# Causal attention of a small language-model tower: one head at a time, or two heads side by side on the halves of TensorE

### What is the reference?

```python
def _L0_attn_ref(x, W_in, b_in, W_out, b_out):
    qkv = (x @ W_in + b_in).reshape(B, L, H, 3 * Dk)
    q, k, v = jnp.split(qkv, 3, axis=-1)
    attn = jnp.einsum('bihd,bjhd->bijh', q, k) * Dk ** (-0.5)
    attn = attn * mask - NEG * (1.0 - mask)          # lower triangle
    attn = jax.nn.softmax(attn, axis=2)
    res = jnp.einsum('bijh,bjhd->bihd', attn, v).reshape(B, L, H * Dk)
    return res @ W_out + b_out + x                   # added to h outside
```

### Which lines change?

The work goes by pairs of heads of one sequence (8 units `u`). Head 0 of a pair lies on partitions 0 to 63, head 1 on 64 to 127, for queries and for keys, high and low parts in tensors of their own; the moves by DMA go away. A score is the sum of three products of 64 rows and a fourth with ones that adds the negated maximum; the two heads' multiplications are issued one after the other on the two row halves, into different banks (st 0 to 3). The approximate rows are queries high times keys high alone, both heads likewise, into sm 0 and 1. The masks are multiplications of 64 rows and 64 columns. In `weigh` the values are stationary (128x64) and the probabilities move, up to 512 columns; the two heads write the two partition halves of one bank. The result comes out transposed, so the transposes before the output projection go away. GpSimd adds the probabilities of a pair over the key tiles; four multiplications with ones (32 columns each) sum that over the partitions; ScalarE copies, VectorE takes the reciprocals (128x512 in two parts), eight DMAs spread them to the layout of the result, and GpSimd multiplies. The loops over heads are unrolled. Here `mask_tables` and `diag8` are constants from the host, and the layout of `w_qk` goes by pairs.

```diff
-VW = 96
-MAX_AT = 64
-MAX_END = MAX_AT + TB
+UNITS = B * H // 2
...
-POOL_CONSTS = 12
+POOL_CONSTS = 4
...
+P_RING = 6
+SUMS = 11
...
+def max_tiles():
+
+    return [[(0, 0, P, 0), (1, 0, 2 * P, 2 * P)], [(2, 0, 3 * P, 0)], [(3, 0, HALF, 0)], [(4, 0, HALF, 0)],
+            [(4, 1, P, 0), (5, 1, 2 * P, 2 * P)], [(5, 0, HALF, 0)], [(6, 0, HALF, 0)], [(6, 1, 3 * P, 0)],
+            [(7, 0, HALF, 0)], [(7, 1, HALF, 0)]]
...
+def score_tiles():
...
+    for half in range(2):
+        out += [[(half, i, min(HALF, HALF * (half + 1) - P * i), 0)] for i in range(4 * half + 2)]
+        out += [[(half, 4 * half + 2, 2 * P, 0), (half, 4 * half + 3, P, 3 * P)]]
...
+        st, sm, pv = bank[0:4], bank[4:6], bank[6:8]
+        heads = (slice(0, DK), slice(DK, P))
...
+            def spread_reciprocals(u):
+
+                sp.wait_ge(rec_ready, 2 * u + 2)
+                if u:
+                    sp.wait_ge(normalised, u)
+                else:
+                    sp.wait_ge(base_ready, 1)
+                for x in range(2):
+                    for half in range(2):
+                        for k in range(2):
+                            rows, first = slice(DK * x + 32 * k, DK * x + 32 * (k + 1)), 32 * (2 * x + half)
+                            sp.dma_start(rec_rows[rows, HALF * half:HALF * (half + 1)], rec[first:first + 32, :]).then_inc(rec_spread, 16)
...
+            def start_sum(u, t, half, width):
+
+                pool.wait_ge(probs_ready, probs_until(u * ST + t + 1))
+                if half == 0 and u:
+                    pool.wait_ge(den_done, u)
+                two = [probs[(u * ST + t - 1 + k) % P_RING] for k in range(2)]
+                if width < HALF:
+                    pool.tensor_copy(acc[:, :, half, 0:HALF - width], two[0][:, :, 0:HALF - width]).then_inc(summed, 1)
+                pool.tensor_tensor(acc[:, :, half, HALF - width:], two[0][:, :, HALF - width:], two[1][:, :, 0:width], ALU.add).then_inc(summed, 1)
+
+            def add_sum(u, t):
+
+                pool.wait_ge(probs_ready, probs_until(u * ST + t + 1))
+                for n, (half, i, width, at) in enumerate(s_tiles[t]):
+                    pool.wait_ge(summed, u * SUMS + sums_until[t] - len(s_tiles[t]) + n)
+                    pool.tensor_tensor(acc[:, :, half, HALF - width:], acc[:, :, half, HALF - width:], probs[(u * ST + t) % P_RING][:, :, at:at + width], ALU.add).then_inc(summed, 1)
+
+            def normalise_heads(u):
+
+                pool.wait_ge(rec_spread, (u + 1) * 8 * 16)
+                for half in range(2):
+                    pool.wait_ge(o_copied[half], u + 1)
+                to = o_t[u // 4][u % 4]
+                pool.tensor_tensor(to, to, rec_rows, ALU.mult).then_inc(normalised, 1)
+
+            for u in range(UNITS):
+                if u + 2 < UNITS:
+                    split_heads(u + 2)
+                start_sum(u, 1, 0, 3 * P)
+                add_sum(u, 2)
+                start_sum(u, 4, 1, HALF)
+                add_sum(u, 5)
+                if u:
+                    normalise_heads(u - 1)
+                for t in range(6, ST):
+                    add_sum(u, t)
+            normalise_heads(UNITS - 1)
...
+            def exponentials(u, t):
+
+                tile = u * ST + t
+                if tile >= P_RING:
+                    act.wait_ge(weighed, tile - P_RING + 1)
+                    act.wait_ge(summed, summed_until(tile - P_RING))
+                act.wait_ge(scores_done, tile + 1)
+                for x in range(2):
+                    for half, i, width, at in s_tiles[t]:
+                        act.activation(probs[tile % P_RING][:, x, at:at + width], st[2 * (t % 2) + x][:, at:at + width], ACT.Exp, scale=DK ** -0.5).then_inc(probs_ready, 1)
...
+            for u in range(UNITS):
+                exponentials(u, 0)
+                exponentials(u, 1)
+                if u:
+                    copy_heads(u - 1, 1)
+                    copy_sums(u - 1)
+                for t in range(2, 6):
+                    exponentials(u, t)
+                copy_heads(u, 0)
+                for t in range(6, ST):
+                    exponentials(u, t)
+                if u + 2 < UNITS:
+                    for c in range(2):
+                        queries_keys(u + 2, c)
...
+            for u in range(UNITS):
+                for m in range(MT):
+                    if u + 1 < UNITS:
+                        maxima(u + 1, m)
+                    if u and m in (3, 5):
+                        reciprocals(u - 1, m // 5)
+                if u + 1 < UNITS:
+                    join_maxima(u + 1)
+                    max_rows(u + 1)
+                if u + 2 < UNITS:
+                    for c in range(2):
+                        low_parts(u + 2, c)
...
+            def score_rows(u, m):
+
+                if m:
+                    pe.wait_ge(rows_used, rows_until(u, m))
...
+                for j, c, width, at in m_tiles[m]:
+                    on_diag, cols = j // 4 == c, max(width, FAST)
+                    for x in range(2):
+                        mm = pe.matmul(sm[x][:, at:at + cols], q_hi[u % 2][heads[x], P * j:P * (j + 1)], k_hi[u % 2][heads[x], HALF * c:HALF * c + cols], start=True, stop=not on_diag)
+                    if on_diag:
+                        for r in range(2):
+                            first = at + width - P + DK * r
+                            for x in range(2):
+                                mm = pe.matmul(sm[x][:, first:first + DK], ahead[r][heads[x], :], ident_b[heads[x], :], start=False, stop=r == 1)
...
+            def scores(u, t):
+
+                tile = u * ST + t
+                if t == 0:
+                    pe.wait_ge(max_row_ready, u + 1)
...
+                if tile >= 2:
+                    pe.wait_ge(probs_ready, probs_until(tile - 1))
+                if t == 1 and 2 <= u + 1 < UNITS:
+                    pe.wait_ge(qk_low, 4 * u + 8)
+                high_q, low_q, high_k, low_k = q_hi[u % 2], q_lo[u % 2], k_hi[u % 2], k_lo[u % 2]
+                for half, i, width, at in s_tiles[t]:
+                    before, on_diag, end = max(FAST - width, 0), i >= 4 * half, HALF * (half + 1)
+                    keys, queries = slice(P * i, P * (i + 1)), slice(end - width - before, end)
+                    to = [st[2 * (t % 2) + x] for x in range(2)]
+                    for x in range(2):
+                        pe.matmul(to[x][:, at - before:at + width], high_k[heads[x], keys], low_q[heads[x], queries], start=True, stop=False)
+                    for x in range(2):
+                        pe.matmul(to[x][:, at - before:at + width], low_k[heads[x], keys], high_q[heads[x], queries], start=False, stop=False)
+                    for x in range(2):
+                        pe.matmul(to[x][:, at - before:at + width], high_k[heads[x], keys], high_q[heads[x], queries], start=False, stop=False)
+                    for x in range(2):
+                        mm = pe.matmul(to[x][:, at - before:at + width], ones_r[heads[x], :], max_row[heads[x], queries], start=False, stop=not on_diag)
+                    if on_diag:
+                        for r in range(2):
+                            for x in range(2):
+                                mm = pe.matmul(to[x][:, at + DK * r:at + DK * (r + 1)], behind[r][heads[x], :], ident_b[heads[x], :], start=False, stop=r == 1)
...
+            def weigh(u, t):
+
+                tile = u * ST + t
+                pe.wait_ge(probs_ready, probs_until(tile + 1))
...
+                for half, i, width, at in s_tiles[t]:
+                    for x in range(2):
+                        mm = pe.matmul(pv[half][heads[x], HALF - width:HALF], v_all[u // 4][u % 4][:, i, heads[x]], probs[tile % P_RING][:, x, at:at + width], start=(i == 0), stop=(i == 4 * half + 3))
+                mm.then_inc(weighed, 1)
+
+            def sum_heads(u):
+
+                pe.wait_ge(summed, (u + 1) * SUMS)
+                pe.wait_ge(max_row_ready, min(u + 2, UNITS))
...
+                for x in range(2):
+                    for half in range(2):
+                        first = 32 * (2 * x + half)
+                        mm = pe.matmul(pv[0][first:first + 32, :], ones_f[:], acc[:, x, half], start=True, stop=True)
+                mm.then_inc(den_done, 1)
+
+            def two_heads(u):
...
+                scores(u, 0)
                 rows(0)
+                scores(u, 1)
                 rows(1)
...
+                if u:
+                    weigh(u - 1, ST - 1)
+                    sum_heads(u - 1)
+                for e in range(1, 5):
+                    rows(2 * e)
+                    scores(u, 2 * e)
+                    scores(u, 2 * e + 1)
+                    rows(2 * e + 1)
+                    weigh(u, 2 * e - 2)
+                    weigh(u, 2 * e - 1)
+                if u + 1 < UNITS:
+                    turn_maxima(u + 1)
+                if u + 2 < UNITS:
+                    project(u + 2, 0)
```

(165 more changed lines are left out.)

375 lines of the change are left out of this document (144 added, 231 removed).

### What does the profiler show before the change?

The page is one execution under the profiler, slowest core; times in us unless marked ns, Lnnn a source line. Parts: engine busy times, 40 slices in busy tenths (PEclk is TensorE's granted clock), DMA queues, the critical chain, the costliest instruction groups (busy, mean ns, idle before and its releaser), DMA issues.

```text
span 663.2 us, 12363 instructions
## 1 busy us (share of the span) xinstructions
PE 602.8 (91%) x4298; PEld 524.5 (79%) x4298; DVE 328.2 (49%) x884; ACT 275.9 (42%) x491; POOL 183.5 (28%) x235
## 2 busy tenths in 40 slices
PE   3686999999999999999999889999999849998992
PEld 2564887888888888888889768888887747897992
DVE  3645665666666666666611756222222588341112
ACT  2273454454545454554433325444442115442330
POOL 9526110121212111111400202111277022027772
PEclk9887999999999999999999998999999978999997
DMA  5221211222222221132201000111112120055984
GB/s 182 64 58 40 43 29 34 47 51 47 51 47 51 47 47 36 29 98 47 48 1 32 1 1 2 33 51 44 32 17 36 33 65 0 1 166 148 233 284 115
DMA packets 43121, 39.70 MB, mean 60 GB/s; under 512 B 10505, under 2 KB 34705, under 8 KB 43042
## 3 DMA queue, kind: packets, MB, share of 16 engines
q1 hardware_dynamic: 36212, 23.15, 12.1%
q0 software_dynamic: 5824, 15.64, 11.2%
q10 hardware_dynamic: 1056, 0.52, 0.3%
HBM read 23.60 MB, written 3.16 MB: 40 GB/s over the span
## 4 chain that ended last, share of the span: by engine, by line
PE 82%; DVE 8%; POOL 2%; ACT 2%; DMA 2%; issue 2%; SPq 0%; POOLq 0%; DVEq 0%; ACTq 0%
PE bank L1326 20%; PE bank L1462 10%; PE bank L1286 7%; PE bank L1307 6%; PE bank L1229 6%; PE bank L1308 5%; PE bank L1231 5%; PE bank L1230 5%; PE bank L1633 3%; PE bank L1604 3%; PE bank L1625 3%; POOL arena L705 2%; PE bank L1288 1%; PE bank L1310 1%; DVE ln L895 1%
## 5 line engine op out<-in xcount | busy, mean ns | idle before, releaser
L756 ACT ACTIVATE arena<-bank 128x512 f32<-128x512 f32 x192 | 92.4, 491 | 128.6 <-PE bank L1310 88.3
L1326 PE MATMUL bank<-arena 128*128 128x96 f32 x1152 | 144.9, 276 | 0.4 <-ACT arena L756 0.4
L1326 PEld LDWEIGHTS bank<-arena 128*128 128x128 f32 x1152 | 140.6, 193 | 4.2 <-issue 0.5
L934 DVE TENSOR_REDUCE max_part<-bank 128x1 f32<-128x512 f32 (+3 forms) x128 | 73.6, 589 | 33.8 <-PE bank L1286 18.6
L1286 PE MATMUL bank<-arena_r 128*128 128x512 f32 (+1 forms) x192 | 77.0, 412 | 3.7 <-DVE max_part L934 3.0
L1307 PE MATMUL bank<-arena_r 128*128 128x512 f32 x192 | 78.6, 409 | 1.8 <-DVE arena_r L946 1.4
L805 ACT ACTIVATE arena<-bank,b 128x512 f32<-128x512 f32 (+2 forms) x96 | 51.6, 546 | 65.2 <-PE bank L1231 65.1
L1462 PE MATMUL bank<-w,arena 128*128 128x128 f32 (+1 forms) x576 | 76.3, 276 | 0.6 <-ACT arena L805 0.6
L1462 PEld LDWEIGHTS bank<-w,arena 128*128 128x128 f32 (+1 forms) x576 | 68.6, 179 | 7.3 <-issue 2.2
L1109 DVE SCALAR_TENSOR_TENSOR arena<-bank,wsel_f,arena 128x128 f32<-128x128 f32 (+1 forms) x72 | 25.1, 350 | 88.0 <-PE bank L1462 87.6
L1308 PE MATMUL bank<-arena_r 128*128 128x512 f32 x192 | 67.3, 350 | 0.0
(11 more groups left out here) (227 smaller groups left out, 1085.7 us busy)
## 6 DMA issues: line engine op xcount, KB each, us to landing
arena<-in_w_g SPq DMA_DIRECT2D x34, 256.0 KB, 4.4
arena_r<-k_high_up POOLq DMA_DIRECT2D x32, 256.0 KB, 4.0
arena_r<-arena_r POOLq DMA_DIRECT2D x16, 256.0 KB, 2.9
w<-in_w_f SPq DMA_DIRECT2D x16, 256.0 KB, 2.8
w<-in_w_g SPq DMA_DIRECT2D x12, 256.0 KB, 3.2
inverse<-in_inverse SPq DMA_DIRECT2D x1, 896.0 KB
fwd_pair<-in_fwd_pair SPq DMA_DIRECT2D x1, 768.0 KB
w_head<-in_w_qk SPq DMA_DIRECT2D x8, 64.0 KB, 1.7
```

What stands on the lines that cost most here:

```text
L756: act.activation(p_t[:, s_first[c]:s_first[c] + width], st[c % 2][:, before:before + width], ACT.Exp, scale=DK ** -0.5).then_inc(probs_rea ...
L934: dve.tensor_reduce(to, sm[m % 2][:, 0:width], AX.X, ALU.max, negate=True).then_inc(rows_used, 1)
L1326: mm = pe.matmul(pv[half][:, VW * (j % 4):VW * (j % 4 + 1)], p_t[:, at:at + P], v_head[b][:, i, :], start=(i == 0), stop=(i == j))
```

### How long did it take before?

| | |
|---|---|
| time, median of 3 runs | 667.64 us (665.6 to 668.53) |
| the profiled execution: time, span | 665.64 us, 663.2 us |
| busy over the span: PE, DVE, ACT, POOL | 602.8, 328.2, 275.9, 183.5 us |
| stage 86 to 200 us (114 us), busy: PE, DVE, ACT, POOL | 113.30, 73.74, 56.55, 17.64 us, clock granted to PE 1.00 |
| stage 200 to 300 us (100 us), busy: PE, DVE, ACT, POOL | 100.00, 66.97, 51.78, 16.93 us, clock granted 1.00 |
| stage 375 to 400 us (25 us), busy: PE, DVE, ACT, POOL | 19.91, 16.43, 8.53, 4.12 us |
| PE MATMUL of `weigh` (L1326), whole span | 1152 records, 144.9 us |
| DVE maximum of 128x512 (L934), 90 to 375 us | 69 + 13 records, 690 ns each |
| ACT exponential (L756), whole span | 192 records, 92.4 us |

### Did it help?

New time over old: 0.951, so faster.

The changed kernel takes 634.91 us (median of 4 runs, 631.04 to 637.99) against 667.34 us before: a ratio of 0.951, 95% interval 0.945 to 0.958, or 32 us less. The profiled execution took 637.99 us, with a span of 636.0 us; it is the slowest of the four, so its marks, set against those of the profiled execution before (span 663.2 us), account for 27 of the 32 us.

What follows compares the result with a forecast made beforehand. TensorE was taken to set the pace, at 36.4 us a pair of heads before. From 667.6 us, 55 saved over eight pairs and 5 added at the start gave about 618, taken as 620 us, range 600 to 650.

Steps and rivals of the forecast that it cites:

- 55 us saved in the eight pairs: Middle of the kernel: a pair of heads falls from 36.4 to 29.5 us, saving 55 us over eight pairs.
- 5 us lost at the start: Start of the kernel: the first pair's maxima now precede everything, costing about 5 us more.
- nothing at the end: End: saved transposes are spent on waiting for the last sum, reciprocal, DMA and product; no term in the sum.
- Values, 18.0 us a pair down to 7.9: Value product on TensorE: two column halves run together, so 18.0 us a pair becomes 7.9, 10.1 less.
- Maxima, 4.2 us a pair down to 2.1: Row maxima on TensorE: 4608 columns a head, both heads side by side, take 2.1 us a pair instead of 4.2.
- scores even at 8.7: Scores on TensorE: twice the multiplications, each on half the rows, keep 8.7 us a pair if the halves overlap.
- near 700: Strongest slower case: row halves do not overlap, scores and maxima cost 11 us more a pair; chance of slower 0.09.
- TensorE's work of 25 us: TensorE's own work for one pair of heads after the change: some 25 us.
- new waits of 4 us: Per pair, 4 us of waits from GpSimd's serial sum, the maxima's single pair of banks and the second score tile.
- 29.5 us for a pair: Time of one pair in the middle after the change, TensorE's work plus new waits: 29.5 us, against 36.4 before.

### Why was the prediction nearly right, and where it was not?

The forecast was 620 us, between 600 and 650; 634.9 us was measured. The sum had three terms: 55 us saved in the eight pairs, 5 us lost at the start, nothing at the end. The time lies inside the range, but the first term came out right in part by luck, and the other two were too small.

**Main cause.** The kernel got faster because the two heads' value products run at once on the two column halves of TensorE. With the same number and width of multiplications, but each at full width, so that no two share the array, the kernel took 671.4 us instead of 634.9 us, where the old kernel took 668.0 us beside it: the overlap is worth 36 us, more than the whole gain of 32 us. All the rest of the change together, without this overlap, gains nothing.

The table gives TensorE's work for one pair of heads in the middle, in us, read from the start of one multiplication to the start of the next, with the idle time taken out.

| | before | after | after, values at full width |
|---|---|---|---|
| value product | 15.5 | 8.8 | 16.5 |
| approximate rows for the maxima | 6.0 | 3.5 | 3.4 |
| scores | 10.3 | 9.6 | 9.6 |
| masks | 1.4 | 1.7 | 1.5 |
| projections, transpose, ones | 3.2 | 4.1 | 3.9 |
| idle | 0.0 | 2.0 | 0.4 |
| a pair | 36.4 | 29.6 | 35.3 |

The last column also answers a rival, that the gain is in keeping the values stationary and moving wide operands: at full width that form costs 16.5 us, no less than the old one's 15.5.

**Values, 18.0 us a pair down to 7.9.** The mechanism was right, the size too good: 15.5 us became 8.8, a saving of 6.7 us and not of 10.1. The 18.0 us came from taking the length of a group of ten records, 1.25 us, as its cost. The next multiplication starts 1.09 us after it, in the kernel before:

```profile
204.02 1.25 PE L1326 MATMUL bank<-arena 128*128 128x96 f32 x10
205.11 0.27 PE L1293 MATMUL bank<-ident,max_cols 128*72 128x128 f32 x1
```

**Maxima, 4.2 us a pair down to 2.1, and scores even at 8.7, if the row halves overlap.** They do overlap: two 64-row multiplications of 512 columns go in 0.23 us. The approximate rows cost more than forecast both times, 6.0 and 3.5 us, and save 2.5 us; the scores went from 10.3 to 9.6. With all four products of a score at full height, and the approximate rows left on the halves, a pair took 39.7 us and the kernel 702.5 us; the forecast had named "near 700" for both without the overlap. The overlap needs no strict alternation of the heads: issuing all products of one head first cost only 7 to 14 us (644.6 us), and doing so with the values nothing (633.6 us).

The Trainium skill, page TensorEngine Tiling (Array Packing), section Key Properties, says that different tiles can load and multiply in parallel; the trace agrees: where all products of one head were issued first, the second head's first product started at 186.76 us, before the first head's last one at 186.98 us.

**TensorE's work of 25 us, new waits of 4 us, and 29.5 us for a pair.** Measured: 29.6 us, and 53.6 us saved from the first score to the last value product, against 55 forecast. That this fits so well is luck: two errors cancel. TensorE's own work was put too low (27.6 us, 8.8 less than before and not some 11) and its waits too high (2.0 us); the forecast's 25 and 4 also make 29, not 29.5. Of the waits, 0.8 us is for GpSimd's sum, in series with the reciprocals and their DMAs, and 0.4 us for the maxima, as expected; 0.6 us is for VectorE's small minimum, which GpSimd holds up and which the forecast did not name. With the product by the reciprocals moved behind the additions a pair took 28.8 us and the kernel 623.9 us; with most of the additions narrowed to 8 columns, 28.7 us and 616.0 us.

**The steps that failed** are the two ends, "about 5 us more" for the first pair's maxima and the saved transposes "spent on waiting" at the end, a net of nil. The start cost 13.4 us, some 2 us of which vary from one execution to the next. The approximate rows begin 4.8 us later; 2.3 us of that is the projection of two heads at once, 31.7 to 36.7 us against 31.5 to 34.2 us. From there it takes 24.2 us to the first score instead of 15.5, with twice the maxima, no second pair of banks to alternate with, and a granted clock of 0.50 from 66 to 86 us, that is 1.2 GHz, after TensorE had waited. The end cost 11.3 us net: 5.6 us of additions outstanding when TensorE is done with the values, then 16 us of ones matmul, copy, reciprocals, DMAs and product, where before the transposes and the projection began at once. Together that is 24.7 us instead of 5; the middle saved 1.4 us less than forecast, and the rest of the profiled run is 1.8 us longer. Of the end, the runs show the part of GpSimd's additions: with them narrowed, the last ones matmul waits for nothing and the stretch to the Fourier part takes 27.5 us instead of 33.9. The reciprocals and their DMAs, and the shares within the start, are read from the trace alone; no run separates them.

### What carries over to other kernels?

When both operands of two independent products use half of the array's rows or columns, place them on different halves. The order in which they are issued mattered little here; what two products on the same half would cost was not run. The price sits elsewhere: whatever the old product did on the side (here the denominators, by a column of ones) needs a new home, and its whole chain, sum, reciprocal, spreading and product, should be laid out so that the engine that sums does not stand waiting for the last pair's reciprocals with additions for the current pair still ahead of it: moving one of GpSimd's instructions behind the others was worth 11 us of 635. Price the first and the last round by themselves: with larger units the fill and the drain grow, and here they took back 25 of the 54 us saved in the middle. And read the cost of pipelined multiplications from start to start: the length of a group, 1.25 us where the next one started after 1.09, made the old value product look 2.5 us a pair dearer than it was.

### What did the runs show of the hardware?

- The row halves of TensorE run as separate streams: where all four products of one head were issued before the other head's, a multiplication on one half started 0.22 us before one issued earlier on the other (186.76 and 186.98 us), and four in a row on one half still overlapped with the other's.
- Two 64-row float32r multiplications of 512 columns on the two row halves go in 0.23 us, and two at full height in 0.46. Eight float32 records of 512 columns on the two column halves took 1.94 us, and 3.70 us at full width.
- VectorE's small minimum of two SBUF operands took 0.16 us before and a median of 1.09 us after, and in seven of the eight pairs it ended within 0.03 us of a GpSimd instruction that was running, an addition once and the product six times (193.46 and 193.43 us, for one). For the first pair, with GpSimd at rest, it took 0.17 us. The Trainium skill, page SBUF — State Buffer, section Who interferes with whom, says that a VectorE instruction with two SBUF inputs contends with a GpSimd instruction that reads SBUF; the trace agrees. In front of the transpose of the maxima, which hangs on it, TensorE idled 0.64 us or more in every pair after the first.
- The reciprocal of 128x256 float32 took 1.74 us, 6.8 ns a column, and that of 128x4 0.18 us: dividing a spread-out row of denominators is dear, as most of those 128 rows were copies (each sum stood in 32 equal rows).
- GpSimd's float32 addition of 128x1024 took 2.38 us, 2.3 ns a column, close to the 2.2 ns of the 128x2048 one before the change (4.50 us).
